# Loads in other pieces on two queues, a shorter warm-up and a short filler in a four-layer graph kernel

**Trace summary.** How to read it: one execution, slowest core, us unless ns; L and a number is a source line. 1 busy time by engine, 2 the same in 40 slices (tenths; PEclk the granted TensorE clock), 3 DMA queues, 4 the chain that set the end, 5 groups by cost and what they waited for, 6 DMA issues and landing times.

```text
span 149.6 us, 3179 instructions; the slowest of 8 cores (147.8 to 149.6 us)
## 1 busy us (share of the span) xinstructions
PE 138.0 (92%) x1094; PEld 131.4 (88%) x1094; DVE 113.5 (76%) x421; ACT 96.0 (64%) x251; POOL 13.3 (9%) x40
## 2 busy tenths in 40 slices
PE   7997999999999999999999997999999999998820
PEld 7876999999999999999899874999999999994810
DVE  0339999999997799999998998914803398459961
ACT  3166877487887399782999955995133588119671
POOL 2000000000000000003000033000303100310150
PEclk9999999999999999999999999999999999999996
DMA  4999100000000000000000000000000000000012
GB/s 120 246 260 346 46 7 2 0 4 0 0 0 4 0 0 0 7 0 0 0 4 0 0 2 2 4 0 0 4 0 0 0 4 0 0 0 2 4 36 104
DMA packets 2319, 4.53 MB, mean 30 GB/s; under 512 B 256, under 2 KB 1152, under 8 KB 2176
## 3 DMA queue, kind: packets, MB, share of 16 engines
q1 hardware_dynamic: 2160, 4.13, 9.1%
q10 hardware_dynamic: 144, 0.20, 0.5%
HBM read 3.81 MB, written 0.52 MB: 29 GB/s over the span
## 4 chain that ended last, share of the span: by engine, by line
PE 74%; DVE 10%; DMA 7%; issue 3%; POOL 2%; SPq 2%; POOLq 1%; ACT 1%; DVEq 0%
PE bank L293 14%; PE bank L504 13%; PE bank L289 8%; PE bank L290 8%; DMA x_all<-x_nat 7%; PE bank L343 6%; PE bank L345 6%; PE bank L493 5%; PE bank L469 3%; PE bank L429 3%; PE bank L553 2%; DVE stats L1046 2%; PE bank L463 2%; POOL rstd L1332 1%; DVE moments L1057 1%
## 5 line engine op out<-in xcount | busy, mean ns | idle before, releaser
L504 PE MATMUL bank<-lifted,adjT 128*128 128x130 f32 x192 | 23.0, 275 | 0.0
L1332 POOL TENSOR_TENSOR rstd<-moments,minus_half 128x2 f32<-128x2 f32 x16 | 11.3, 707 | 128.0 <-DVE moments L1057 128.0
L504 PEld LDWEIGHTS bank<-lifted,adjT 128*128 128x128 f32 x192 | 22.2, 191 | 0.0
L343 PE MATMUL bank<-adjT_hi,hN_hi 128*128 128x256 f32 x72 | 19.0, 290 | 0.0
L345 PE MATMUL bank<-adjT_lo,hN_hi 128*128 128x256 f32 x72 | 18.5, 283 | 0.0
L289 PE MATMUL bank<-mT_hi,w_hi 128*128 128x256 f32 x60 | 17.9, 300 | 0.0
L290 PE MATMUL bank<-mT_hi,w_lo 128*128 128x256 f32 x60 | 16.9, 283 | 0.0
L293 PE MATMUL bank<-mT_lo,w_hi 128*128 128x256 f32 x60 | 16.5, 284 | 0.0
L345 PEld LDWEIGHTS bank<-adjT_lo,hN_hi 128*128 128x128 f32 x72 | 13.8, 191 | 0.0
L343 PEld LDWEIGHTS bank<-adjT_hi,hN_hi 128*128 128x128 f32 x72 | 13.7, 191 | 0.0
L293 PE MATMUL bank<-adjT_hi,hN_lo 128*128 128x256 f32 x72 | 13.0, 284 | 0.0
(11 more groups left out here) (171 smaller groups left out, 357.9 us busy)
## 6 DMA issues: line engine op xcount, KB each, us to landing
adjT<-adj_tr SPq DMA_DIRECT2D x4, 256.0 KB, 7.8
mask<-adj_nat SPq DMA_DIRECT2D x1, 1024.0 KB, 10.6
x_all<-x_nat SPq DMA_DIRECT2D x2, 256.0 KB, 7.4
out<-x_all SPq DMA_DIRECT2D x4, 128.0 KB, 2.1
temp<-temp_pack SPq DMA_DIRECT2D x1, 448.0 KB, 8.9
temp<-temp_pack SPq DMA_DIRECT2D x1, 384.0 KB, 8.7
keep<-keep_pack ACTq DMA_DIRECT2D x1, 194.5 KB, 5.1
late<-late_pack SPq DMA_DIRECT2D x1, 66.0 KB, 9.4
```

What stands on the lines that cost most here:

```text
L343: mm(messages_in(g, a), hN_hi[g][:, j, :], adjT_hi[:, a, j, :], start=(j == 0), stop=False, skip_group_check=True)
L504: last = mm(cheb_rows(g, power, b)[:, t, :], adjT[:, b, j, tile(t)], lifted[g][:, nth, j, :], start=False, stop=(j == NT - 1), skip_group_ ...
L1332: tt(rstd[i][g][:, tiles], moments[i][g][:, tiles, 1], minus_half[:, tiles], ALU.pow).then_inc(rstd_ready[g], 1)
```

**Timings so far.**

| | before |
|---|---|
| time, median of 3 runs | 151.06 us (150.97 to 151.06) |
| profiled execution: its own time | 151.41 us |
| profiled execution: span of the slowest core | 149.6 us |
| TensorE matmul busy | 138.0 us (92%) |
| VectorE, ScalarE, GpSimd busy | 113.5, 96.0, 13.3 us |
| share of TensorE in the chain that ended last | 74% |
| mean granted TensorE clock of that core | 0.990 |
| DMA packets, bytes | 2319, 4.53 MB |

**Task.**

```python
def step(h, _):                       # layer 0: five steps of a gated graph network
    m_in = jnp.einsum('nm,bmd->bnd', in_matrix, h)     # in_matrix = out_matrix = adj
    m_out = jnp.einsum('nm,bmd->bnd', out_matrix, h)
    av = jnp.concatenate([m_in, m_out], axis=-1)
    u3 = h @ u3_w.T + u3_b
    z = jax.nn.sigmoid(av @ w3_w.T + w3_b + u3)
    r = jax.nn.sigmoid(av @ w4_w.T + w4_b + u3)
    hv = jnp.tanh(av @ w5_w.T + w5_b + (r * h @ u5_w.T + u5_b))
    h = (1.0 - z) * h + z * hv
    return (h, None)
...
x = _layernorm(x + gated(x, adj, w3, u3, w4, w5, u5, 5))
x = _layernorm(x + attention(x, adj, W, a_src, a_dst))          # layer 1: masked softmax over rows
x = _layernorm(x + chebyshev(x, adj, adj, weight_1))            # layer 2: powers 0 to 3 of adj
x = _layernorm(x + pair_softmax(x, a, adj, adj))                # layer 3: e = (x a_i)_i + (x a_j)_j, centred,
                                                                # scaled, leaky, softmax over i, times x, sigmoid
```

**Change tried.**

1. The loads are cut and ordered anew, over two queues. SyncE: the first half of graph 0's nodes, adjacency quarters (0,0) and (1,0), w4 alone, then w5 and w3, the attention weight, and the natural adjacency. ScalarE: `keep`, the second half of graph 0's nodes, quarters (0,1) and (1,1), graph 1's nodes, `late` and the Chebyshev weights. `u5T` moves from `keep` to `late`; the input `x_nat` is laid out by halves.
2. The sum of w4's halves is a stage of its own, which waits for w4's load only; the sums of w5 and w3 wait for theirs.
3. Seven warm-up products instead of twelve.
4. Six products of the constant tile ahead of graph 1's first gather, after graph 1's third norm has been written.
5. The stage lists of TensorE, ScalarE and VectorE are reordered throughout; the stages are the same otherwise.

The diff, cut to its core (of the reordered lists only TensorE's and VectorE's starts and TensorE's end are shown):

```diff
 KEEP = dict(ident=(0, 128), u3T=(128, 256), w3_b=(256, 257), u3_b=(257, 258), w4_b=(258, 259), w5_b=(259, 260),
-            u5_b=(260, 261), u5T=(261, 389))
-LATE = dict(a_src=(0, 1), a_dst=(1, 2), a_i=(2, 3), a_j=(3, 4), w_gatT=(4, 132))
+            u5_b=(260, 261))
+LATE = dict(a_src=(0, 1), a_dst=(1, 2), a_i=(2, 3), a_j=(3, 4), w_gatT=(4, 132), u5T=(132, 260))
...
         def _(sp):
-            sp.dma_start(x_all[:, 0], x_nat[0]).then_inc(x_loaded[0], 16)
-            sp.dma_start(adjT[:, 0, 0:HT, :], adj_tr[0]).then_inc(adjT_loaded[0], 16)
-            sp.dma_start(adjT[:, 0, HT:NT, :], adj_tr[1]).then_inc(adjT_loaded[1], 16)
-            sp.dma_start(adjT[:, 1, 0:HT, :], adj_tr[2]).then_inc(adjT_loaded[2], 16)
-            sp.dma_start(adjT[:, 1, HT:NT, :], adj_tr[3]).then_inc(adjT_loaded[3], 16)
-            gates_end, end = TEMP["w3T"][1], TEMP["cheb"][1]
-            sp.dma_start(temp[:, 0:gates_end], temp_pack[:, 0:gates_end]).then_inc(gates_loaded, 16)
-            sp.dma_start(x_all[:, 1], x_nat[1]).then_inc(x_loaded[1], 16)
-            sp.dma_start(late[:, :], late_pack).then_inc(late_loaded, 16)
+            def quarter(a, part):
+                sp.dma_start(adjT[:, a, part * HT:(part + 1) * HT, :], adj_tr[2 * a + part]).then_inc(
+                    adjT_loaded[2 * a + part], 16)
+
+            def weights(first, last, loaded):
+                a, b = TEMP[first][0], TEMP[last][1]
+                sp.dma_start(temp[:, a:b], temp_pack[:, a:b]).then_inc(loaded, 16)
+
+            sp.dma_start(x_all[:, 0, 0:HT], x_nat[0, 0]).then_inc(x_first_loaded, 16)
+            quarter(0, 0)
+            quarter(1, 0)
+            weights("w4T", "w4T", w4_loaded)
+            weights("w5T", "w3T", gates_loaded)
             sp.dma_start(w_ext[:, 0:D], w_gat).then_inc(gat_loaded, 16)
-            sp.dma_start(temp[:, gates_end:end], temp_pack[:, gates_end:end]).then_inc(temp_loaded, 16)
             sp.dma_start(mask[:, :, :], adj_nat).then_inc(adjN_loaded, 16)
...
-            def keep_warm(g, nth, products):
-
-                pe.wait_ge(edge_scores_ready[1], 1)
+            def keep_warm(products):
+
+                pe.wait_ge(normal_ready[2][1], 2)
                 for _ in range(products):
-                    mm(prow_bank(1)[:, 0:P], mean_of[:, :], mean_of[:, :], start=True, stop=True)
+                    mm(gather_bank(1, 0)[:, 0:P], mean_of[:, :], mean_of[:, :], start=True, stop=True)
...
-                    (warm_up, 12), (start_turn, 0, 0), (start_turn, 0, 1), (state_part, 0, 0, 0),
-                    (state_part, 0, 0, 1), (message_high, 0, 0, 0, 0), (message_high, 0, 0, 0, 1),
-                    (message_high, 0, 0, 1, 0), (message_high, 0, 0, 1, 1), (start_turn, 1, 0), (r_high, 0, 0, 0),
-                    (r_low, 0, 0, 0), (r_high, 0, 0, 1), (r_low, 0, 0, 1), (fold,), (candidate_part, 0, 0, 0),
-                    (z_sum, 0, 0, 0), (z_sum, 0, 0, 1), (start_turn, 1, 1), (candidate_part, 0, 0, 1),
+                    (warm_up, 7), (start_turn, 0, 0), (start_turn, 0, 1), (state_part, 0, 0, 0),
+                    (message_high, 0, 0, 0, 0), (message_high, 0, 0, 0, 1), (message_high, 0, 0, 1, 0),
+                    (message_high, 0, 0, 1, 1), (state_part, 0, 0, 1), (r_high, 0, 0, 0), (start_turn, 1, 0),
+                    (r_low, 0, 0, 0), (r_high, 0, 0, 1), (r_low, 0, 0, 1), (message_high, 1, 0, 1, 0), (fold,),
+                    (message_high, 1, 0, 0, 0), (message_low, 1, 0, 0, 0), (message_low, 1, 0, 1, 0),
+                    (message_high, 1, 0, 0, 1), (message_low, 1, 0, 0, 1), (z_sum, 0, 0, 0), (z_sum, 0, 0, 1),
...
-                    (gather, 0, 2), (gather, 0, 3), (edge_row, 2), (edge_offset, 2), (edge_offset, 3), (gather, 1, 0),
-                    (gather, 1, 1), (gather, 1, 2), (gather, 1, 3)):
+                    (pair_sums, 1), (pair_row, 1), (gather, 0, 2), (gather, 0, 3), (edge_row, 2), (edge_offset, 2),
+                    (edge_offset, 3), (keep_warm, 6), (gather, 1, 0), (gather, 1, 1), (gather, 1, 2), (gather, 1, 3)):
...
                 act.dma_start(keep[:, :], keep_pack).then_inc(keep_loaded, 16)
+                act.dma_start(x_all[:, 0, HT:NT], x_nat[0, 1]).then_inc(x_loaded[0], 16)
+                for a in range(2):
+                    act.dma_start(adjT[:, a, HT:NT, :], adj_tr[2 * a + 1]).then_inc(adjT_loaded[2 * a + 1], 16)
+                act.dma_start(x_all[:, 1].rearrange("p (a t) d -> p a t d", a=2),
+                              x_nat[1].rearrange("a p t d -> p a t d")).then_inc(x_loaded[1], 16)
+                act.dma_start(late[:, :], late_pack).then_inc(late_loaded, 16)
+                a, b = TEMP["cheb"]
+                act.dma_start(temp[:, a:b], temp_pack[:, a:b]).then_inc(temp_loaded, 16)
...
+            def w4_sum():
+
+                dve.wait_ge(w4_loaded, 16)
+                tt(w_sum[:, 0:D], w["w4T"][:, 0:D], w["w4T"][:, D:2 * D], ALU.add).then_inc(sums_ready, 1)
...
-                    (constants,), (biases,), (u3_parts,), (bias_halves,), (u5_half,), (adj_low, 0, 0),
-                    (adj_low, 0, 1), (taken_low, 0, 0, 0), (adj_low, 1, 0), (weight_sums,), (w4_parts,),
-                    (w34_difference,), (taken_low, 0, 0, 1), (w5_parts,), (w34_parts,), (reset, 0, 0, 0),
+                    (constants,), (u3_parts,), (biases,), (bias_halves,), (adj_low, 0, 0), (adj_low, 0, 1),
+                    (taken_low, 0, 0, 0), (w4_sum,), (w4_parts,), (adj_low, 1, 0), (taken_low, 0, 0, 1),
+                    (weight_sums,), (natural_rest,), (w34_difference,), (reset, 0, 0, 0), (reset, 0, 0, 1),
+                    (w5_parts,), (w34_parts,), (reset_low, 0, 0, 0), (u5_half,), (reset_low, 0, 0, 1),
```

More of the change, by code:

```diff
@@ L46, in build @@
 def build(nc, x_nat, adj_nat, adj_tr, keep_pack, late_pack, temp_pack, w_gat, out):
-    G, _, NT, D = x_nat.shape
+    G, _, _, HT, D = x_nat.shape
+    NT = 2 * HT
     N = NT * P
     H = N // 2
-    HT = NT // 2
     LAST = STEPS - 1
@@ L78, in build @@
         mask = wide("mask", [NT, N])
-        keep, temp = wide("keep", [KEEP["u5T"][1]]), wide("temp", [TEMP["cheb"][1]])
-        late = wide("late", [LATE["w_gatT"][1]])
+        keep, temp = wide("keep", [KEEP["u5_b"][1]]), wide("temp", [TEMP["cheb"][1]])
+        late = wide("late", [LATE["u5T"][1]])
         k = {n: keep[:, a:b] for n, (a, b) in KEEP.items()}
@@ L216, in gathered_last @@
             return t if g and t >= HT else t // HT * HT + 1
[L218 to L219 removed]
+        (keep_loaded, late_loaded, x_first_loaded, w4_loaded, gates_loaded, temp_loaded, gat_loaded, adjN_loaded, stored) = sems(
+            "keep_loaded late_loaded x_first_loaded w4_loaded gates_loaded temp_loaded gat_loaded adjN_loaded stored")
         adjT_loaded = [sem(f"adjT_loaded{q}") for q in range(4)]
         x_loaded, = pairs("x_loaded")
[L222 to L225, removed]
+        (constants_ready, exponent_ready, adj_hi_ready, adj_lo_ready, biases_ready, sums_ready,
+         halved_ready, folded_ready, folded_copied, mask_ready) = sems(
+            "constants_ready exponent_ready adj_hi_ready adj_lo_ready biases_ready sums_ready "
+            "halved_ready folded_ready folded_copied mask_ready")
         weight_steps, cheb_steps, cheb_ready = sems("weight_steps cheb_steps cheb_ready")
@@ L565, in _ @@
[L565 to L574, removed]
@@ new lines, in _ @@
+                    (candidate_state, 0, 0, 0), (candidate_state, 0, 0, 1), (message_high, 1, 0, 1, 1),
+                    (message_low, 1, 0, 1, 1), (state_part, 1, 0, 0), (r_high, 1, 0, 0), (r_low, 1, 0, 0),
+                    (state_part, 1, 0, 1), (r_high, 1, 0, 1), (r_low, 1, 0, 1), (candidate_part, 1, 0, 0),
+                    (to_natural, 0, 0, 0), (to_natural, 0, 0, 1), (z_sum, 1, 0, 0), (z_sum, 1, 0, 1),
+                    (message_high, 0, 1, 0, 0), (candidate_part, 1, 0, 1), (candidate_state, 1, 0, 0),
@@ new lines, in _ @@
+                    (candidate_state, 1, 0, 1), (message_high, 0, 1, 0, 1), (message_low, 0, 1, 0, 0),
+                    (state_part, 0, 1, 0), (message_low, 0, 1, 0, 1), (message_high, 0, 1, 1, 0),
+                    (message_low, 0, 1, 1, 0), (message_high, 0, 1, 1, 1), (message_low, 0, 1, 1, 1),
+                    (to_natural, 1, 0, 0), (to_natural, 1, 0, 1), (r_high, 0, 1, 0), (r_low, 0, 1, 0),
+                    (state_part, 0, 1, 1), (r_high, 0, 1, 1), (r_low, 0, 1, 1), (message_high, 1, 1, 0, 0),
@@ new lines, in _ @@
+                    (z_sum, 0, 1, 0), (message_high, 1, 1, 1, 0), (message_low, 1, 1, 1, 0), (z_sum, 0, 1, 1),
+                    (message_low, 1, 1, 0, 0), (message_high, 1, 1, 0, 1), (message_low, 1, 1, 0, 1),
+                    (candidate_part, 0, 1, 0), (candidate_state, 0, 1, 0), (candidate_part, 0, 1, 1),
+                    (message_high, 1, 1, 1, 1), (message_low, 1, 1, 1, 1), (state_part, 1, 1, 0), (r_high, 1, 1, 0),
+                    (candidate_state, 0, 1, 1), (r_low, 1, 1, 0), (state_part, 1, 1, 1), (r_high, 1, 1, 1),
```

(131 more changed lines are left out.)

215 lines of the change are left out of this document (44 added, 171 removed).

**Estimate beforehand.** TensorE was taken to bound the kernel between the loads and the last softmax. Start -0.8, middle 0 and tail +0.1 gave -0.7 us, so 150.4 us, range 149.1 to 152.2.

**Effect.** Run time went up by 3.4%.

The change made the kernel slower: 156.12 us (155.96 to 156.31) against 151.06 us, a ratio of 1.0336 with a 95% interval of 1.0318 to 1.0354. The forecast was 150.4 us.

What follows compares the result with a forecast made beforehand.

Steps and rivals of the forecast that it cites:

- the term of -0.8 us for the start: Start: w4 ahead of w5 and w3 lands perhaps half a us sooner, node turn moved behind first r products; -0.8 us.
- The credit itself: Start: gates can start near 12.6 instead of 13.63 us; 0.8 us of that 1.0 kept as gain.
- The rival that was named: Message products fall to half rate after the shorter warm-up: up to 3.7 us, half expected, so 152.2 us; slower 0.27.
- The tail: Before graph 1's first gather: twelve filler passes, 1.5 us, fit the gap; no gain, perhaps 0.1 us lost.
- The middle: Between start and tail: same products in another order on an engine that hardly waits; 0, up to 0.5 us either way.

**Why the prediction was wrong.**

- **The main cause.** The loads in two queues let 1 MB of natural adjacency, which has its first use only in the third step of layer 0 (at 46 us), run beside the loads that TensorE waits for. Issued at 3.61 us in SyncE's queue, it took its share of the traffic from graph 1's nodes and the `late` pack (operands of a small early stage of weight products) in ScalarE's queue: the pack landed 12.8 to 14.1 us after its issue, where it had been 7.9 to 9.4 us. On the slowest core the products that turn graph 1's nodes came 1.75 us later than on that core before, TensorE waited 1.57 us for the pack, the granted clock fell to 0.50 behind that wait until about 22.9 us, and passes came every 0.21 instead of 0.12 us, about another 2.7 us. With the adjacency issued only once the pack had landed, the kernel took 151.28 us, and with all these loads in one queue 150.87 us, instead of 156.12; the kernel before took 150.8 us beside them.
- **The step that failed** was the one on the loads, the term of -0.8 us for the start: bytes ahead of a load were counted over both queues as if they were one list, and the turn of graph 1's nodes was put at 13.2 us. The order within a queue says nothing of what the other queue sends meanwhile. The nodes landed near 13.6 us on the core with the longest span, some 1.7 us later than on that core before instead of the gain forecast, and in a run where the pack's stage was moved behind other work one core got them only at 15.1 us.
- **The credit itself was not earned either.** The gates were to start near 12.6 instead of 13.63 us. They started at 11.33 to 14.43 us over the eight cores, where it had been 11.91 to 13.63, later on four of them. The prediction read the start of the weight sum at 12.17 us as the landing of the weights; on that core they had landed about 0.4 us before that (issued at 3.06 us, 8.7 us to landing), and the sum started right behind VectorE's earlier work. With the loads in one queue the gates did start at 10.67 to 11.46 us, and the time was that of the kernel before.
- **The step that was missing**: the `late` pack had no term at all. Reordering the stages was put at 0 because TensorE hardly waited in the middle. But in a list where TensorE has to wait in order, the pack's stage then stood behind the first four message passes of graph 1, ready at about 15.15 us on the slowest core, and the pack landed only near 16.6 us (12.2 us on that core before), though it had been issued 1.1 us earlier. Moving only that stage later gave back some 1.4 us (154.9 us).
- **The rival that was named was the wrong one.** The prediction feared that seven warm-up products would leave the message products at half rate. On some cores they did: on one, 16 passes took 5.71 us, with a median pass of 634 ns against 379. But with twelve products back the kernel took 155.78 us, as where the messages ended sooner TensorE waited longer for the pack.
- **The tail was close to right**: the fillers fill an idle gap; the time from the edge offsets to the gather is 3.29 us in both kernels and the gather takes 3.99 against 4.00 us. The forecast of 0.1 us of cost was not seen.
- **The middle was right only from layer 1 on**: from the first attention projection to the last gather's start it is 68.9 us, 69.1 before. Ahead of that, in layer 0, the wait and the half rate between 15 and 23 us cost about 1.57 + 2.7 = 4.3 us on the slowest core, where 0, with up to 0.5 us either way, was forecast. With the loads in one queue the other four parts of the change together come to a ratio of 1.0031 [0.9996, 1.0065], so they bring nothing that can be measured.

The Trainium skill says of this, in "DMA: Bandwidth & Descriptors", section "Issuing engines are not separate DMA queues", that transfers started by different engines run on the same 16 DMA engines and interleave, and that starting them from several engines saves only issue time. The traces agree: the last of the loads lands at about 17.5 us on the slowest core of either kernel, and over the first 20 us the engines moved 191 GB/s before and 190 GB/s after the change; what has changed is who lands first.

What stays open is the exact share of the half rate. With filler products ahead of the pack's stage six of eight cores kept a granted clock of 1.00 from 12 to 40 us and were still 2.1 to 3.5 us longer than the same cores before the change, while the two at 0.94 were 5.3 and 5.9 us longer; these are cores of one execution, and their landings differ, so the difference is not the price of the clock alone. Nor was it tried which part of the 5 us the early adjacency costs through the nodes and which through the pack; moving the pack's stage took away one of the two waits and left the other, 3.04 us on one core.

**What to carry to other kernels.**

Put a large load that is needed late behind the urgent ones in the same queue, or hold its issue until they have landed: here a second queue gave it a share of the same traffic at once. When a list of stages is reordered, write down for each stage near the start which load it waits for and when that lands; a stage that is cheap itself, like the one here whose six passes take 0.53 us when nothing is late, stops the engine for its load. And reckon with a wait of TensorE early in a kernel twice, once for itself and once for the rate that may follow it. Compare one core with itself before and after: the slowest core can be another one, and its times then show a gain or a loss that no core had.

**What the runs showed of the hardware that was not expected.**

A short wait can be followed by a long stretch at half rate. On the slowest core TensorE stood from about 12.6 to 13.7 us, worked until 15.1, stood until 16.7, and the granted clock then read 0.67, 0.50 and stayed at 0.50 (the 1.2 GHz level) until 22.9 us although passes followed each other without a break; a wait of 0.74 us on another core of the same run left it at 1.00. Cores of one run differ in this: that execution's spans run from 151.6 to 154.5 us, and the time is set by the core that is hit hardest. Also, the granted clock in the windows reads 1.00 where the passes show otherwise: the warm-up's passes start 0.22 us apart at the very start and the slow message products of core 0 took 634 ns, both under a granted clock of 1.00, so the durations of passes are the better witness there.
